# Identity and exponent made on GpSimd, the small constants loaded behind x, and 43 waits carried by their operations

### What does this kernel compute?

```python
# x, ctx: (128, 64, 128); seen by both layers as the shapes in their einsums
c = layernorm(x); q = ctx_1024
cq = einsum('bcd,bqd,d->bcq', c, q, w_cq) + b_cq
s = (c @ w_c + b_c)[:, :, None] + (q @ w_q + b_q)[:, None, :] + cq
a = softmax(s, axis=2)
c2q = einsum('bcq,bqd->bcd', a, q)
b_att = softmax(max(s, axis=2), axis=1)
q2c = einsum('bc,bcd->bd', b_att, c)[:, None, :]
x = x + concatenate([c, c2q, c * c2q, c * q2c], -1) @ W_l.T + b_l
t = layernorm(x).reshape(B, 8, T // 8, D)            # expert e has tokens 8e to 8e+7
h = gelu(einsum('becd,edf->becf', t, W1) + b1[None, :, None, :])
x = x + (einsum('becf,efd->becd', h, W2) + b2[None, :, None, :]).reshape(B, T, D)
```

### What does the change do?

GpSimd makes the 128x128 identity with an affine_select over the tile of ones, and sets a tile `mhalf` of -0.5. Both leave the block `first`, which shrinks from 138 to 8 columns and is loaded behind all four loads of x. In 43 places a wait instruction goes and the operation behind it carries the wait. Where there were two waits or more, the others stay instructions ahead of it.

```diff
-A_IDENT, A_WCQ, A_WC, A_WQ, A_MHALF, A_MASK, A_BSUM, A_COLS = 0, 128, 129, 130, 131, 133, 135, 138
+A_WCQ, A_WC, A_WQ, A_MASK, A_BSUM, A_COLS = 0, 1, 2, 3, 5, 8
...
             load_x(0)
             load_x(1)
-            sp.dma_start(first[:], first_d).then_inc(first_in, 16)
             load_x(2)
             load_x(3)
+            sp.dma_start(first[:], first_d).then_inc(first_in, 16)
...
-                sp.wait_ge(y_ready, e1)
-                sp.dma_start(out_d[:, e0:e1, :], y[:, e0:e1, :]).then_inc(stored, 16)
+                sp.dma_start(out_d[:, e0:e1, :], y[:, e0:e1, :])._wait_ge(y_ready, e1).then_inc(stored, 16)
...
             nc.gpsimd.memset(ones[:], 1.0).then_inc(ones_ready, 1)
+            nc.gpsimd.memset(mhalf[:], -0.5).then_inc(mhalf_ready, 1)
+            nc.gpsimd.affine_select(ident, ones[:], [[-1, P]], ALU.is_equal, 0.0, base=0, channel_multiplier=1)._wait_ge(ones_ready, 1).then_inc(ident_ready, 1)
             nc.gpsimd.memset(c1[:, :, D:D + 1], 1.0).then_inc(c_ones_ready, 1)
...
             def power(g):
-                pool.wait_ge(veps_done, g + 1)
-                pool.wait_ge(first_in, 16)
-                nc.gpsimd.tensor_tensor(rstd[:, tiles(g)], veps[:, tiles(g)], first[:, A_MHALF:A_MHALF + TILES],
-                                        ALU.pow).then_inc(rstd_ready, 1)
+                if g == 0:
+                    pool.wait_ge(mhalf_ready, 1)
+                nc.gpsimd.tensor_tensor(rstd[:, tiles(g)], veps[:, tiles(g)], mhalf[:],
+                                        ALU.pow)._wait_ge(veps_done, g + 1).then_inc(rstd_ready, 1)
...
             def scale_q(n):
                 act.wait_ge(qT_in[n], 16)
-                act.wait_ge(first_in, 16)
                 nc.scalar.activation(qcT[:, r], qT[:, r], ACT.Identity, bias=first[:, A_WC:A_WC + 1],
-                                     scale=first[:, A_WCQ:A_WCQ + 1]).then_inc(qc_ready[n], 1)
+                                     scale=first[:, A_WCQ:A_WCQ + 1])._wait_ge(first_in, 16).then_inc(qc_ready[n], 1)
...
             def gelu(e):
-                act.wait_ge(hb_ready, e + 1)
-                nc.scalar.activation(h[:, e, :, :], hb[:, e, :, :], ACT.Gelu_apprx_tanh).then_inc(h_ready, 1)
+                nc.scalar.activation(h[:, e, :, :], hb[:, e, :, :], ACT.Gelu_apprx_tanh)._wait_ge(hb_ready, e + 1).then_inc(h_ready, 1)
...
             def add_eps(g):
-                dve.wait_ge(mv_done, g + 1)
-                nc.vector.tensor_scalar(veps[:, tiles(g)], mv[:, tiles(g), 1], EPS, None, ALU.add).then_inc(veps_done, 1)
+                nc.vector.tensor_scalar(veps[:, tiles(g)], mv[:, tiles(g), 1], EPS, None, ALU.add)._wait_ge(mv_done, g + 1).then_inc(veps_done, 1)
...
             def normalise(g):
-                dve.wait_ge(rstd_ready, g + 1)
                 for t in range(g * TILES, (g + 1) * TILES):
                     last = nc.vector.tensor_scalar(c[:, t, :], x[:, t, :], mv[:, t, 0:1], rstd[:, t:t + 1], ALU.subtract, ALU.mult)
+                    if t == g * TILES:
+                        last._wait_ge(rstd_ready, g + 1)
                 last.then_inc(c_ready[g], 1)
...
             def transpose_c(g):
                 pe.wait_ge(c_ready[g], 1)
                 if g == 0:
-                    pe.wait_ge(first_in, 16)
+                    pe.wait_ge(ident_ready, 1)
...
```

More of the change, by code:

```diff
@@ L87, in build @@
         ones = sb("ones", [P, P])
+        identity = sb("identity", [P, P])
+        mhalf = sb("mhalf", [P, TILES])
         stat = sb("stat", [P, NT, 6])
@@ L112, in build @@
         c = c1[:, :, 0:D]
-        ident = first[:, A_IDENT:A_IDENT + P]
+        ident = identity[:]
         bank = [es.enter_context(nc.psum_tensor(f"bank{n}", [P, 512], F32)) for n in range(8)]
@@ L133, in build @@
         stored = sem("stored")
+        ident_ready, mhalf_ready = sem("ident_ready"), sem("mhalf_ready")
         ones_ready, c_ones_ready, own_ready, bsum_ready = sem("ones_ready"), sem("c_ones_ready"), sem("own_ready"), sem("bsum_ready")
@@ L224, in _ @@
             nc.gpsimd.memset(ones[:], 1.0).then_inc(ones_ready, 1)
+            nc.gpsimd.memset(mhalf[:], -0.5).then_inc(mhalf_ready, 1)
+            nc.gpsimd.affine_select(ident, ones[:], [[-1, P]], ALU.is_equal, 0.0, base=0, channel_multiplier=1)._wait_ge(ones_ready, 1).then_inc(ident_ready, 1)
             nc.gpsimd.memset(c1[:, :, D:D + 1], 1.0).then_inc(c_ones_ready, 1)
             def power(g):
-                pool.wait_ge(veps_done, g + 1)
-                pool.wait_ge(first_in, 16)
-                nc.gpsimd.tensor_tensor(rstd[:, tiles(g)], veps[:, tiles(g)], first[:, A_MHALF:A_MHALF + TILES],
-                                        ALU.pow).then_inc(rstd_ready, 1)
+                if g == 0:
+                    pool.wait_ge(mhalf_ready, 1)
+                nc.gpsimd.tensor_tensor(rstd[:, tiles(g)], veps[:, tiles(g)], mhalf[:],
+                                        ALU.pow)._wait_ge(veps_done, g + 1).then_inc(rstd_ready, 1)
             def power2(k):
                 e = part(k)
-                pool.wait_ge(veps2_done, k + 1)
-                nc.gpsimd.tensor_tensor(rstd2[:, e], veps2[:, e], first[:, A_MHALF:A_MHALF + e.stop - e.start],
-                                        ALU.pow).then_inc(rstd2_ready, 1)
+                nc.gpsimd.tensor_tensor(rstd2[:, e], veps2[:, e], mhalf[:, 0:e.stop - e.start],
+                                        ALU.pow)._wait_ge(veps2_done, k + 1).then_inc(rstd2_ready, 1)
             def add_bl(p):
                 pool.wait_ge(xe_in, 16)
-                pool.wait_ge(later_in, 16)
                 nc.gpsimd.tensor_tensor(xb[:, pair(p), :], xe[:, pair(p), :],
-                                        later[:, B_BL:B_BL + D].unsqueeze(1).to_broadcast([P, 2, D]), ALU.add).then_inc(xb_ready, 1)
+                                        later[:, B_BL:B_BL + D].unsqueeze(1).to_broadcast([P, 2, D]), ALU.add)._wait_ge(later_in, 16).then_inc(xb_ready, 1)
             def add_b2(p):
                 pool.wait_ge(x2_ready, p + 2)
-                pool.wait_ge(b2_in, 16)
-                nc.gpsimd.tensor_tensor(xr[:, pair(p), :], x2[:, pair(p), :], b2[:, pair(p), :], ALU.add).then_inc(xr_ready, 1)
+                nc.gpsimd.tensor_tensor(xr[:, pair(p), :], x2[:, pair(p), :], b2[:, pair(p), :], ALU.add)._wait_ge(b2_in, 16).then_inc(xr_ready, 1)
             def scale_q(n):
@@ L253, in scale_q @@
                 pool.wait_ge(qT_in[n], 16)
-                pool.wait_ge(first_in, 16)
                 nc.gpsimd.tensor_scalar(qcT[:, r], qT[:, r], first[:, A_WCQ:A_WCQ + 1], first[:, A_WC:A_WC + 1],
-                                        ALU.mult, ALU.add).then_inc(qc_ready[n], 1)
+                                        ALU.mult, ALU.add)._wait_ge(first_in, 16).then_inc(qc_ready[n], 1)
             def copy_c(g):
-                pool.wait_ge(ctt_copied, g + 1)
-                nc.gpsimd.tensor_copy(by_expert(cT, g), from_rows(cTt[:, toks(g)])).then_inc(ct_copied[g], 1)
+                nc.gpsimd.tensor_copy(by_expert(cT, g), from_rows(cTt[:, toks(g)]))._wait_ge(ctt_copied, g + 1).then_inc(ct_copied[g], 1)
             def weights(g):
                 pool.wait_ge(rden_ready, g + 1)
-                pool.wait_ge(exp_done, g + 1)
                 nc.gpsimd.tensor_tensor(abd[:, tiles(g), :, :], e_sm[:, tiles(g), :].unsqueeze(2).to_broadcast([P, TILES, 2, T]),
                                         rden[:, tiles(g), :].unsqueeze(3).to_broadcast([P, TILES, 2, T]),
-                                        ALU.mult).then_inc(abd_ready[g], 1)
+                                        ALU.mult)._wait_ge(exp_done, g + 1).then_inc(abd_ready[g], 1)
             def c_by_q2c(g):
                 pool.wait_ge(ct_copied[g], 1)
-                pool.wait_ge(q2c_ready, g * 2 // NG + 1)
-                nc.gpsimd.tensor_tensor(by_expert(c_q2cT, g), by_expert(cT, g), per_batch(g), ALU.mult).then_inc(c_q2c_ready[g], 1)
+                nc.gpsimd.tensor_tensor(by_expert(c_q2cT, g), by_expert(cT, g), per_batch(g), ALU.mult)._wait_ge(q2c_ready, g * 2 // NG + 1).then_inc(c_q2c_ready[g], 1)
             power(0)
@@ L322, in exp_scores @@
                                                 accum_out=den[:, n:n + 1])
+                    if t == 0:
+                        last._wait_ge(nmax_ready, g + 1)
                 last.then_inc(exp_done, 1)
             def exp_rows(n):
-                act.wait_ge(msub_ready, n + 1)
                 nc.scalar.activation(bexp[:, half(n), :].rearrange("p t (r h) -> p t r h", h=2),
-                                     msub[:, half(n), :].unsqueeze(2).to_broadcast([P, HT, Q // 2, 2]), ACT.Exp).then_inc(bexp_ready, 1)
+                                     msub[:, half(n), :].unsqueeze(2).to_broadcast([P, HT, Q // 2, 2]), ACT.Exp)._wait_ge(msub_ready, n + 1).then_inc(bexp_ready, 1)
             def copy_a(g):
-                act.wait_ge(at_done, g + 1)
```

(77 more changed lines are left out.)

14 lines of the change are left out of this document (4 added, 10 removed).

### What did one profiled run look like?

How to read it: one execution, slowest core, us unless ns; L and a number is a source line. 1 busy time by engine, 2 the same in 40 slices (tenths; PEclk the granted TensorE clock), 3 DMA queues, 4 the chain that set the end, 5 groups by cost and what they waited for, 6 DMA issues and landing times.

```text
span 50.9 us, 1342 instructions; the slowest of 8 cores (49.6 to 50.9 us)
## 1 busy us (share of the span) xinstructions
PE 43.7 (86%) x376; PEld 39.8 (78%) x376; DVE 29.9 (59%) x116; ACT 17.6 (35%) x48; POOL 16.8 (33%) x30
## 2 busy tenths in 40 slices
PE   0899980499999999999999999899589999999910
PEld 0999960579868688896789998789389999999900
DVE  0003149980657677769992898899937346843320
ACT  0000001973339749346300002235992415760000
POOL 3000005779005040398084158578491000000000
PEclk9999999999999999999999999999999999999999
DMA  0195499999999996998999810000000110002121
GB/s 0 52 138 70 112 338 370 375 232 197 303 329 258 232 184 145 332 332 309 380 322 329 325 61 3 6 0 6 0 0 0 39 64 13 0 0 103 64 91 52
DMA packets 3463, 7.84 MB, mean 154 GB/s; under 512 B 384, under 2 KB 1664, under 8 KB 3456
## 3 DMA queue, kind: packets, MB, share of 16 engines
q1 hardware_dynamic: 3456, 7.76, 54.2%
HBM read 7.23 MB, written 0.52 MB: 153 GB/s over the span
## 4 chain that ended last, share of the span: by engine, by line
PE 63%; DMA 10%; DVE 8%; issue 7%; ACT 3%; SPq 2%; POOL 2%; DVEq 0%; POOLq 0%; ACTq 0%
PE bank L795 15%; PE bank L721 12%; DMA x_sb<-x 10%; PE bank L637 9%; PE bank L783 7%; PE bank L715 4%; PE bank L667 3%; PE bank L646 3%; PE bank L656 3%; PE bank L677 2%; PE bank L701 2%; SPq L190 2%; POOL rstd L237 2%; PE bank L687 2%; ACT L346 1%
## 5 line engine op out<-in xcount | busy, mean ns | idle before, releaser
L637 PE MATMUL bank<-ones 128*128 128x128 f32 x70 | 11.0, 315 | 1.4 <-POOL ones L224 1.4
L637 PEld LDWEIGHTS bank<-ones 128*128 128x128 f32 x70 | 10.1, 225 | 1.6 <-issue 1.4
L795 PE MATMUL bank<-w_sb,h 128*128 128x128 f32 x64 | 7.7, 276 | 0.8 <-ACT h L346 0.8
L795 PEld LDWEIGHTS bank<-w_sb,h 128*128 128x128 f32 x64 | 7.4, 192 | 1.0 <-issue 1.0
L783 PE MATMUL bank<-x2nT,w_sb 128*128 128x128 f32 x64 | 7.8, 277 | 0.0
L783 PEld LDWEIGHTS bank<-x2nT,w_sb 128*128 128x128 f32 x64 | 7.4, 192 | 0.3 <-issue 0.2
L529 DVE TENSOR_TENSOR hb<-bank,later_sb 128x512 f32<-128x512 f32 x8 | 5.4, 683 | 1.4 <-PE bank L783 1.4
L407 DVE BATCH_NORM_STATS2 stat<-x_sb 128x6 f32<-128x128 f32 x8 | 1.9, 285 | 6.4 <-DMA x_sb<-x 6.3
L346 ACT ACTIVATE h<-hb 128x512 f32<-128x512 f32 x8 | 4.7, 624 | 2.1 <-DVE hb L529 2.1
L231 POOL TENSOR_TENSOR rstd<-veps,first_sb 128x2 f32<-128x2 f32 x4 | 2.8, 704 | 7.5 <-DVE veps L418 7.5
L341 ACT ACTIVATE x2nT<-bank 128x256 f32<-128x256 f32 (+1 forms) x5 | 1.7, 341 | 9.9 <-PE bank L767 9.9
(11 more groups left out here) (63 smaller groups left out, 70.7 us busy)
## 6 DMA issues: line engine op xcount, KB each, us to landing
w_sb<-w SPq DMA_DIRECT2D x8, 512.0 KB, 17.1
x_sb<-x SPq DMA_DIRECT2D x4, 128.0 KB, 5.2
qT_sb<-qT SPq DMA_DIRECT2D x2, 256.0 KB, 5.3
q_sb<-q SPq DMA_DIRECT2D x1, 512.0 KB, 8.0
xe_sb<-xe SPq DMA_DIRECT2D x1, 512.0 KB, 9.7
b_sb<-b SPq DMA_DIRECT2D x1, 512.0 KB, 13.7
out<-y SPq DMA_DIRECT2D x3, 128.0 KB, 1.7
later_sb<-later SPq DMA_DIRECT2D x1, 336.0 KB, 5.9
```

Source lines behind the costliest of these rows:

```text
L637: nc.tensor.matmul(psW, ones[:], ones[:], start=True, stop=True)
L795: last = nc.tensor.matmul(psY[e % 2][:, 0:D], h[:, e, f, :], w[:, e, 1, f * D:(f + 1) * D], start=(f == 0), stop=(f == FC - 1))
```

### What were the times without the change?

| | us |
|---|---|
| median of 3 runs (lowest, highest) | 52.32 (52.07, 52.66) |
| the profiled execution's own time | 52.38 |
| its span on the slowest core, 6 | 50.9 |
| spans of the other cores | 49.6 to 50.4 |
| TensorE matmuls busy | 43.7 (86%) |
| VectorE busy | 29.9 (59%) |
| ScalarE busy | 17.6 (35%) |
| GpSimd busy | 16.8 (33%) |
| DMA x in the chain that ended last | 10% of the span |
| the chain's steps by "issue" | 7% of the span |

### What was predicted before the run?

TensorE was taken to bound the kernel, 86% of the span busy. The sum was 52.32 - 0.25 (start) - 0.79 (table load) - 0.1 (hops) = 51.2 us, with a range of 50.7 to 52.0 us.

### Did it help?

The changed kernel takes 50.17 us (50.02 to 50.30, 4 runs) against 52.23 us (52.07 to 52.66, 4 runs) of the kernel before. The profiled execution took 50.02 us. Core 6 is its slowest, as before, with a span of 48.5 us against 50.9.

A forecast was written before the change was run, and what follows sets the result against it.

The forecast's parts named there:

- both places: The two TensorE gaps called open to the change: 2.18 us before the first transposes, 0.79 us behind the Gelu table load.
- The table load: Before the first Gelu: the load begins at 33.92 us, no longer behind the wait for hb; TensorE's whole 0.79 us idle goes.
- The hops between engines in the second normalisation: From z to x2n, in the stage of the first Gelu: shorter hops, an estimated 0.1 us.
- The start: Before the first transposes: three or four folded waits at 0.05 us each, plus a little from the third x pair: 0.25 us.
- "a little": Unsized part of the start's 0.25 us: the third x pair, which VectorE reads before it normalises, helped by the block's later issue.
- the gain is kept: Behind the first Gelu's stage TensorE runs without a gap to the end, so the gain stays in the time.
- The rival: Table load takes over the wait, 0.79 us stays; later `first` delays scaled q and scores: 52.3 us; within 1% had 0.20.

The follow-up runs named there:

- experiment 5: The changed kernel with its block of 8 columns issued between the second and third pair of x: 49.93 us against 51.78, ratio 0.963.
- experiment 6: All 43 waits carried, the block of 138 columns with identity and exponent kept as before but issued behind x: 50.84 us, ratio 0.979 to the kernel before.
- experiment 4: The changed kernel with loads and constants as before (138 columns between the second and third x pairs), 43 waits carried: 50.41 us against 51.86, ratio 0.974.
- experiment 1: The kernel before with one edit, the first Gelu's wait carried by the Gelu itself: 50.91 us against 51.86, ratio 0.980.

### Experiments 5 and 6: what held the start

Two kernels with all 43 waits carried. The first is the changed kernel with its block of 8 columns issued between the second and the third pair of x. The second is that of experiment 4 with its block of 138 columns issued behind x:

```diff
 # experiment 5
             load_x(1)
+            sp.dma_start(first[:], first_d).then_inc(first_in, 16)    # 8 columns
             load_x(2)
             load_x(3)
-            sp.dma_start(first[:], first_d).then_inc(first_in, 16)
 # experiment 6
             load_x(1)
-            sp.dma_start(first[:], first_d).then_inc(first_in, 16)    # 138 columns
             load_x(2)
             load_x(3)
+            sp.dma_start(first[:], first_d).then_inc(first_in, 16)
```

> The changed kernel with one line moved: the block of small constants, now 8 columns, is issued between the second and the third pair of x again. Nothing in the start reads it before the scaled q. Theory 1, the start gained because the third pair of x lands earlier, which VectorE reads before it normalises the first: its moments started at 6.3 to 7.3 us with the block ahead and at 4.8 to 6.9 us with it behind. Then this kernel loses part of the gain, 0.3 to 0.6 us, about 50.1 us if the changed kernel takes 49.75 on this chip (0.959 of before), and the moments start near 6.5 us again on most cores. Theory 2, the start gained because the power of the first pair no longer waits for the block (6.1 to 6.7 us on three cores before): no loss, within 0.15 us of the changed kernel.

> All 43 waits carried, the block of 138 columns with identity and exponent in it as before, but issued behind the four loads of x. Now the first power waits for a block that lands last. Theory 2, that dependence is what the own-made constants remove: the power starts when the block lands, at about 6.5 to 8 us, TensorE's first transposes fall to 9 us or later on the slower cores, and the time is 0.2 to 0.8 us over that of the kernel with the waits alone (0.974 of before), so 50.7 to 51.3 us. Theory 1, the order is all: as fast as the changed kernel, 49.8 to 50.0 us.

Measured, experiment 5: 49.93 us against 51.78, ratio 0.963 (0.956 to 0.970), against 0.959 of the changed kernel. The difference of 0.2 us lies within the intervals: whether the order alone is worth anything is not settled, and they do not rule out the lower end of theory 1's 0.3 to 0.6 us. The first transposes of the median core began at 8.14 us, beside 8.20 after the change. The third pair's moments did start late again (5.6 to 6.9 us), as theory 1 said, yet the first transposes stood at 8.60 us on the slowest core, 0, beside 8.71 after the change: VectorE finished that work while GpSimd made the power (6.98 to 7.71 us in the chain of waits), which it needed in any case. On four other cores the normalisation did come directly behind the third pair; on two of them the transposes waited for it (7.64 and 8.50 us), on two TensorE was still busy with the ones.

Measured, experiment 6: 50.84 us, ratio 0.979 (0.970 to 0.988), the slowest of the four kernels with all waits carried, though not clear of experiment 4 (0.964 to 0.984). Timeline of its slowest core, 3:

```profile
5.63 0.15 DVE L402 TENSOR_SCALAR veps<-mv 128x2 f32<-128x2 f32 x1
7.78 1.38 POOL L230 TENSOR_TENSOR rstd<-veps,first_sb 128x2 f32<-128x2 f32 x2 [6.46 <-DMA first_sb<-first]
8.51 0.60 DVE L406 TENSOR_SCALAR c<-x_sb,mv,rstd 128x128 f32<-128x128 f32 x2 [2.73 <-POOL rstd L230]
...
9.37 0.41 PE L622 MATMUL bank<-first_sb,c 128*128 128x128 f32 x2 [2.01 <-DVE c L406]
```

veps even of the second pair is done at 5.78 us, and the power waits until 7.78 for the block; on seven of the eight cores the power's wait ends with this DMA, and on all eight the first normalisation waits for the power. So the block moved behind x gains nothing while the first power reads it, and theory 2 holds. But where the block is ahead of the third pair, the same wait costs nothing. Core 3 of the kernel before, start:

```profile
6.70 0.70 POOL L231 TENSOR_TENSOR rstd<-veps,first_sb 128x2 f32<-128x2 f32 x1 [5.38 <-DMA first_sb<-first]
7.09 0.49 DVE L407 BATCH_NORM_STATS2 stat<-x_sb 128x6 f32<-128x128 f32 x2 [2.18 <-DMA x_sb<-x]
...
7.84 0.15 DVE L418 TENSOR_SCALAR veps<-mv 128x2 f32<-128x2 f32 x1
7.93 0.60 DVE L423 TENSOR_SCALAR c<-x_sb,mv,rstd 128x128 f32<-128x128 f32 x2
...
8.80 0.41 PE L646 MATMUL bank<-first_sb,c 128*128 128x128 f32 x2 [1.21 <-DVE c L423]
```

The power did wait for the block here, but it was over at 7.40 us. VectorE normalises at 7.93 us, directly behind its work on the third pair of x, for which it had waited until 7.09. In experiment 4 it is so on all eight cores: the normalisation starts at 6.89 to 7.99 us, each time 0.06 us behind the start of the short operation (veps of the second pair) that follows the third pair's moments.

The four kernels with all waits carried differ in the start alone, on their slowest cores. Span of the slowest core less the start of its first transposes:

| kernel | first transposes | span | difference |
|---|---|---|---|
| changed kernel | 8.71 | 48.5 | 39.8 |
| experiment 5 | 8.60 | 48.4 | 39.8 |
| experiment 4 | 8.84 | 48.6 | 39.8 |
| experiment 6 | 9.37 | 49.1 | 39.7 |
| kernel before | 9.55 | 50.9 | 41.4 |
| experiment 1, core 4 | 9.05 | 49.5 | 40.5 |

### Why the prediction fell short

The direction and both places were right, and every one of its sizes was too small. The time fell by 2.1 us (by 2.40 us in the slowest core's span, 50.9 - 48.5), where 1.14 were forecast.

The main cause of the measured gain is the 43 carried waits, and of them the one ahead of the first Gelu. With the waits carried and the loads as before, the kernel took 50.41 us against 51.86, ratio 0.974, which is 1.36 us less (interval 0.8 to 1.9); with the wait of the first Gelu alone carried it took 50.91 us, ratio 0.980, which is 1.05 us less (interval 0.7 to 1.4). Before, ScalarE stood in a wait instruction until hb, the input of the Gelu, was there, and loaded the Gelu's table for 1.28 us after that. With the wait on the Gelu, the load ran while hb was being made. The Trainium skill, "ScalarE: Activation LUTs", section "Step-by-step: what each stage is for", says that the compiler places the load right before the activation that needs it; the trace agrees, and adds that a wait instruction ahead of the activation is then ahead of the load too, while a carried one is not. The same page, section "What ACT_TABLE_LOAD costs", gives about 1283 ns for the load and about 1380 ns of drain. The first figure is this trace's mean of 1283 ns; the second does not show here, as the copy ahead ends at 32.61 us, the load runs from 32.63 to 33.91, and the Gelu starts at 33.93 us.

Step by step:

- The table load was forecast to give the 0.79 us that TensorE idled. Right in its mechanism and small in its size: the stretch from the second expert's first layer to the second layer fell from 3.70 to 2.76 us, by 0.94. The idle time was 0.79; the rest, 0.15 us, is that the two runs of products now overlap at their border (the first is drawn to 35.04 us, the second begins at 34.88), where before the second began after a pause. With that one wait an instruction again in the changed kernel, the stretch took 3.54 us, 0.78 more, and the time was 50.64 us, 0.7 us given back by the ratios.
- The hops between engines in the second normalisation were forecast at 0.1 us. This is the term missed by most, and it failed by its scope: I counted one stage, and the carried waits act along the whole chain. Between the first transposes and the second expert's first layer 0.42 us went, and behind the first product of the second layer 0.20 more, 0.62 in all. The kernel with the waits alone shows both (23.39 and 13.62 us against 23.83 and 13.82), and the kernel with the loads alone shows neither. On core 6, 0.20 of the 0.42 are gone when the second sum over the rows starts, 13.50 us after the first transposes and not 13.70, where TensorE waits for ScalarE and VectorE in the chain of the batch softmax; the rest goes after that, up to the transposes of the second normalisation's result. The gap from the end of veps (the variance with epsilon) to GpSimd's power of it is 0.08 us after the change; it had been 0.21 at the start, where two wait instructions stood in it, and 0.14 in the second normalisation, where there was one.
- The start was forecast at 0.25 us: shorter hops, and "a little" from a third pair of x that lands earlier. On core 6 the first transposes came 0.84 us earlier, but core 6 had the latest start of the eight cores in the execution before; on the median core it was 0.58 us. In the time it was worth about 0.5 us by estimate: that is what is left of 2.1 us when the 1.56 us of the other stretches (0.42, 0.94 and 0.20) are taken off, and the loads and constants alone measured 0.47 us with the waits as instructions (51.40 against 51.86). The step that failed is reading the start from one core, where the second pair of x held the first normalisation. On five others it began directly behind VectorE's work on the third pair, for which VectorE had waited until 6.53 to 7.09 us; after the change one core still waited for it. The large block of constants did hold GpSimd's first power on three of these five (6.13, 6.35 and 6.70 us), but the power was over 0.5 to 0.8 us before the normalisation, so this wait held nothing up. It does once the block of 138 columns is moved behind x and still read: then it held the power on seven of eight cores, at 50.84 us.
- What lets the third pair land earlier is in part open. With the block back between the second and the third pair, but small and with the constants made on GpSimd, the ratio was 0.963 against 0.959, which the intervals do not separate; with the large block in that place it was 0.974. These two differ in the size of the block and in who makes the constants, and no run separates them. How much is the scatter of landing times stays open too: the first loads, issued alike, landed at 3.4 to 4.5 us in these traces.
- An earlier x could not give much more: after the change TensorE's first transposes follow its own 36 warm-up passes without a pause on six of eight cores.
- That the gain is kept, as TensorE runs without a gap from the second layer to the end, held.
- The rival, that the table load takes over the wait and the later block holds up the scores, did not happen in either half.

### What carries over to other kernels?

Look at what stands between a wait and the operation it is meant for. If an engine's table load, or any setup the compiler puts ahead of the operation, sits behind a wait instruction, put the wait on the operation itself: one such edit gave 1.05 us here, where all 43 gave 1.36. A constant that an early operation reads is worth making on an idle engine before its load is moved back: moved back and still read early, it gained nothing here. And a price read from the slowest core of one execution is checked on the other seven, since which of several loads comes last differs between them.

### What did the runs show of the hardware?

- The 36 passes of the first products of ones took 5.7 us on one core and 7.2 us on another in the same execution of the kernel before, with a granted clock shown as 1.00. On core 6 of the kernel before TensorE passed 12 of them from 3 to 5 us and 20 from 5 to 7. On core 6 of the changed kernel they took 7.08 us, with 12 in the 2 us from 3 us on; eight later ones took 1.06 us. Which core is quick changed from run to run. Since the start now hangs on them on most cores, this scatter enters the time.
- A wait carried by its operation shortens a hop from VectorE to GpSimd: 0.14 us with one wait instruction and 0.21 with two before, 0.08 after.
- A table load of ScalarE stood behind a wait instruction (0.98 us of idle time, then 1.28 us of load) and ran ahead of a wait carried by the Gelu. In the changed kernel it began 0.02 us behind the operation ahead of it and ended 0.02 us ahead of the Gelu.
- An earlier x is worth little beyond the arrival of qT. In the kernel with the loads alone, one core had its first transposes at 7.98 us and still waited 0.58 us for the scaled q, whose chain began when qT landed at 9.12 us and went through a table load of 1.28 us. With the Gelu's wait alone carried, the three cores whose transposes began at 7.70 to 7.77 us took 24.60 to 24.79 us to the second expert's first layer, where the other five took 23.81 to 23.83. The wait for qT could be carried in the same way; that was not tried.
